# First layer's attention as one stage with its projections; leaner first norm, restacked expert weights, five score banks in the second layer's tail

## What was changed

`project_rope`, `attend` and `project_out` become one stage, `attend_wide`, without loops at run time. Work goes in 8 groups of 4 heads; chunks of the next group's projection, its transposes, its values and the previous group's output projection are jobs put between the attention items. Narrow and wide query tiles alternate. The gate is multiplied into `wo`, the clamps of the gates move into this stage, and 6 MB of expert weights are copied within device memory into one array, from which one DMA per tile loads them.

```diff
-ORDER = [0, 2, 4, 6, 7, 5, 3, 1]
+ORDERS = [[0, 4, 1, 5, 2, 6, 3, 7], [0, 7, 1, 6, 2, 5, 3, 4]]
 def start(core, ins, c, later):
+            for layer in range(LAYERS):
+                act.dma_start(wm[:, layer]..., ins[f"L{layer}_wmod"]).then_inc(loaded[layer], 16)
...
-            for gate, sgn, mag in (...):       # clamp of the gates, six operations each
+        norm(..., mod_ready=(scaled, SCALED), between=lambda dve: take_mod(dve, 0))
 def norm(...):
+            if i == 0 and between is not None:
+                between(dve)
-def project_rope(core, c, b, wqkv, rope, Qp, Kp, V):
-def attend(core, c, U, Qp, Kp, V, ctxT, q_orders, k_heads):
-def project_out(core, c, b, layer, units, ctxT, wo):
+def attend_wide(core, c, ins, wqkv, rope, wo, stacked):
+    U, HPG = 2, 4
+    GROUPS = B * H // HPG
+    tiles = [(G, a, i) for G in range(GROUPS) for a in range(HPG // U) for i in ORDERS[a]]
...
+    for k in range(TPB, CHUNKS):
+        n = (k // TPB - 1) * N + SPREAD * (k % TPB)
+        jobs[n] = ("project", k)
+        jobs[n + 6] = ("turn", k)
+        if k % 2:
+            jobs[n + 3] = ("values", k // 2)
+    for G in range(GROUPS):
+        for half in range(OUTS):
+            jobs[(G + 1) * N + SPREAD * 2 * (half + 1) + 3] = ("output", OUTS * G + half)
...
+        score = [s.psum(f"score{i}", [P, S]) for i in range(2)]
+        probT_ps = [s.psum(f"probT_ps{i}", [P, BANK]) for i in range(2)]
+        ctx_ps = s.psum("ctx_ps", [P, BANK])
+        side = s.psum("side", [P, BANK])
...
+            for G in range(GROUPS):            # sync: second order of the queries
+                for j, (t0, t1) in enumerate(PIECES):
+                    sp.wait_ge(t_read, G * TPB + t1)
+                    sp.dma_start(Qs[G % 2][0:HD0, ...], QK[G % 2][HD0:P, 0, ...]).then_inc(swapped[j], 16)
+                    sp.dma_start(Qs[G % 2][HD0:P, ...], QK[G % 2][0:HD0, 0, ...]).then_inc(swapped[j], 16)
+                if G == 1:
+                    stacked.stack(sp, ins)
...
+            def context(p, slice_no):          # tensor
+                if i < TPB // 2 and slice_no == 0:
+                    return
+                first = 0 if i < TPB // 2 else (i + 1) // U * slice_no
...
+            for n in range(TOTAL):             # tensor
+                if n < ITEMS:
+                    scores(n)
+                if n in jobs:
+                    wait_read(pe, ...)
+                    run(jobs[n])
+                ... inverse of an earlier tile, where it has no room beside probabilities
+                if 0 <= n - TURN < ITEMS:
+                    turn(n - TURN)
+                if 0 <= n - CONTEXT < ITEMS:
+                    context(*divmod(n - CONTEXT, U))
...
+            for n in range(TOTAL):             # vector
+                if tile_at(n, NORMALISE) is not None:
+                    normalise(tile_at(n, NORMALISE))
+                if n < ITEMS:
+                    row_max(n)
+                take_inverse(dve, dve.tensor_copy, n, 0)
+                if 0 <= n - TURN < ITEMS:
+                    evacuate(dve, dve.tensor_copy, n - TURN, 0)
+                kind, k = jobs.get(n, ("none", 0))
+                if kind == "project":
+                    rotate(k)
+                if kind == "output":
+                    add_output(k)
+                if tile_at(n, INVERT) is not None:
+                    invert(tile_at(n, INVERT))
...
+            for k in range(TPB, CHUNKS):       # gpsimd
+                rotate(k)
+                low_part(k)
...
+class Stacked:
+        self.rows = core.nc.dram_tensor("stacked", [NE, P, 3, FF], F32).ap()
+class Experts:
+    AHEAD = 4
+        sp.dma_start(self.ring[a][:], self.stacked.rows...[:, bass.ds(e, 1)]).then_inc(self.staged[a], 16)
 def sorted_experts(core, c, experts, r):
-                sp.dma_start(w_up[a][:], up(e)).then_inc(w_staged[a], 16)
-                sp.dma_start(w_up2[a][:], up2(e)).then_inc(w_staged[a], 16)
-                sp.dma_start(w_down[a][:], down(e)).then_inc(w_staged[a], 16)
+                    experts.load(sp, r, AHEAD * (it + 1) + k, k)
 def attend_narrow(core, c, w):
+        wider = [mx[SPARE][:, 0, :], mx[SPARE][:, 1, :]] + [st[(ALONE + i) % RINGS][:] for i in range(RINGS)]
+            return st[n % RINGS][:] if n < ALONE else wider[(n - ALONE) % len(wider)]
 def block0(core, c, ins, stacked):
-        for b in range(B):
-            project_rope(core, c, b, wqkv, rope, Qp, Kp, V)
-            attend(core, c, 2, Qp, Kp, V, ctxT, 2, 2)
-            project_out(core, c, b, 0, H // 2, ctxT, wo)
+        attend_wide(core, c, ins, wqkv, rope, wo, stacked)
...
+        shared_expert(core, c, w, 0, acc, ..., fetch=fetch)   # fetch loads the first four tiles' weights
+        sorted_experts(core, c, experts, r)
```

More of the change, by code:

```diff
@@ L184, in _ @@
+        norm(block, buffers, c, 0, SA, CA, x_ready=(x_in, 16), ident_ready=(made, 4), mod_ready=(scaled, SCALED),
+             between=lambda dve: take_mod(dve, 0))
         @block.vector
         def _(dve):
[L186 to L208, removed]
+            take_mod(dve, 1)
@@ L211, in norm_modulate @@
+            for layer in range(LAYERS):
+                dve.wait_ge(spread, layer + 1)
+                dve.tensor_copy(c.gate_b_all[:, layer], row_ps[layer][:])
 def norm_modulate(core, c, layer, shift, scale, zeros=None):
@@ L223, in norm_buffers, with norm @@
             [s.sem(f"centered{i}") for i in range(B)])
-def norm(block, buffers, c, layer, shift, scale, zeros=None, x_ready=None, ident_ready=None, mod_ready=None):
+def norm(block, buffers, c, layer, shift, scale, zeros=None, x_ready=None, ident_ready=None, mod_ready=None,
+         between=None):
     mod = c.mod[layer]
@@ L513, in turns @@
-        def turns(eng, item_tasks, tile_tasks):
-            for n in range(N):
-                steps(n, FIRST, item_tasks, tile_tasks)
-            with eng.Fori(1, LOOPS, 1) as it:
-                for n in range(N):
-                    steps(n, it, item_tasks, tile_tasks)
-            for n in range(N, N + NORMALISE + 1):
-                steps(n, LOOPS - 1, item_tasks, tile_tasks)
+        bank = {}
+        warm_banks = [score[i][:, k * BANK:(k + 1) * BANK] for i in range(2) for k in range(2)]
@@ new lines, in attend_wide, with wait_read @@
+        turn_banks = [side[:], probT_ps[0][:], probT_ps[1][:]]
+        for kind, kinds, banks in (("a", ("project", "values"), warm_banks), ("t", ("turn",), turn_banks)):
+            for n, job in enumerate([job for job in warm if job[0] in kinds]):
+                bank[job] = banks[n % len(banks)]
+        for job in queue:
+            bank[job] = side[:]
+        def wait_read(eng, job):
+            kind, k = job
+            eng.wait_ge({"project": rope_read, "values": v_read, "turn": t_read, "output": o_read}[kind], k + 1)
@@ L522, in _, with tile_at @@
+        def tile_at(n, lag):
+            p, rest = divmod(n - lag, U)
+            return p if rest == 0 and 0 <= p < len(tiles) else None
         @block.sync
         def _(sp):
[L524 to L531 removed]
@@ L540, in _ @@
         @block.tensor
         def _(pe):
-            def scores(it, n):
-                p, h = items[n]
-                a, i = tiles[p]
-                if n % (N // 2) == 0:
-                    pe.wait_ge(staged[a], (it + 1) * (16 * DMAS))
-                pe.wait_ge(exped, it * N + n + 1)
-                out = score[n % 2]
-                for order in range(q_orders):
-                    for k0 in range(0, width[p], BANK):
-                        k1 = min(k0 + BANK, width[p])
-                        pe.matmul(out[:, k0:k1], Qs[a][:, order, h, i * P:(i + 1) * P],
-                                  Ks[a][:, h if k_heads > 1 else 0, k0:k1], start=(order == 0),
-                                  stop=(order == q_orders - 1 and k1 < width[p]))
-                pe.matmul(out[:, i * P:width[p]], c.identb[:], c.causal[:], start=False,
-                          stop=True).then_inc(scored, 1)
@@ L558, in turn @@
-            def turn(it, n):
-                p, h = items[n]
-                pe.wait_ge(exped, it * N + n + 1 + 2)
-                for k in range(chunks[p]):
-                    m = first_chunk[n] + k
-                    pe.wait_ge(evac[m % 2], it * (n_chunks // 2) + m // 2 + 1)
-                    for j in range(4 * k, min(4 * k + 4, tiles[p][1] + 1)):
-                        last = pe.transpose(probT_ps[m % 2][:, (j % 4) * P:(j % 4 + 1) * P],
-                                            prob[n % 2][:, j * P:(j + 1) * P], c.identf[:])
-                    last.then_inc(t_done, 1)
@@ L570, in context, with project @@
-            def context(it, p, slice_no):
-                a, i = tiles[p]
-                if slice_no == 0:
-                    pe.wait_ge(ctx_done, it * TILES + p + 1)
-                    pe.wait_ge(inv_ready, it * TILES + p + 1)
-                    pe.transpose(ctx_ps[p % 2][:, 1, :], inv_b[p % 2][:].rearrange("p h d -> p (h d)"), c.identf[:])
```

(216 more changed lines are left out.)

520 lines of the change are left out of this document (212 added, 308 removed).

## The program it belongs to

```python
mod = (silu(L0_c) @ L0_wmod).reshape(2, 6, 1, 128)
sa, ca, ga, sb, cb, gb = (mod[:, j] for j in range(6))
ga = (2 * (ga >= 0) - 1) * maximum(abs(ga), 0.25)          # gb the same
h = layernorm(x) * (1 + ca) + sa
x = x + ga * attn0(h)      # 16 heads of 64, rope on q and k, causal softmax, output projection
h = layernorm(x) * (1 + cb) + sb
x = x + gb * ffn0(h)       # shared geglu expert + top-1 of 8 geglu experts, 128 -> 512 -> 128
# second layer: the same mod and norms,
x = x + ga * attn1(h)      # 16 heads of 8, low-rank parts added to the weights, causal softmax
x = x + gb * ffn1(h)       # expert-choice routing over 8 experts
```

## Where the time went without the edit

| | |
|---|---|
| median of 3 runs | 1362.44 us (1356.86 to 1364.23) |
| profiled execution | 1357.57 us, its span 1355.8 us |
| TensorE matmul busy | 1124.8 us, 83% |
| VectorE busy | 854.3 us, 63% |
| ScalarE busy | 688.2 us, 51% |
| GpSimd busy | 292.6 us, 22% |
| DMA | 79.68 MB, 59 GB/s over the span |
| mean granted TensorE clock | 0.926 of full speed |

### One profiled run, no edit

The page is one execution under the profiler, slowest core; times in us unless marked ns, Lnnn a source line. Parts: engine busy times, 40 slices in busy tenths (PEclk is TensorE's granted clock), DMA queues, the critical chain, the costliest instruction groups (busy, mean ns, idle before and its releaser), DMA issues. The chain is left out here.

```text
span 1355.8 us, 27290 instructions
## 1 busy us (share of the span) xinstructions
PE 1124.8 (83%) x9227; PEld 716.2 (53%) x9227; DVE 854.3 (63%) x1772; ACT 688.2 (51%) x1577; POOL 292.6 (22%) x304
## 2 busy tenths in 40 slices
PE   5977999999997799999967799667888888541797
PEld 4445766677443576667735688433333332231477
DVE  6975777777397577777743233579888783345243
ACT  2884666666288466666622111245776677420221
POOL 2860000000186000000012200562111121101672
PEclk8998999999999899999986899889999998765799
DMA  4004222320000322232002498121200000040242
GB/s 147 1 12 113 63 64 76 98 75 0 1 1 17 108 64 64 84 99 65 0 0 82 147 282 239 41 35 31 34 2 3 1 2 1 1 116 1 57 90 30
DMA packets 78181, 79.68 MB, mean 59 GB/s; under 512 B 9952, under 2 KB 61072, under 8 KB 77968
## 3 DMA queue, kind: packets, MB, share of 16 engines
q1 hardware_dynamic: 70288, 71.61, 18.8%
q0 software_dynamic: 4352, 5.38, 2.0%
q10 hardware_dynamic: 3456, 1.57, 0.4%
HBM read 34.22 MB, written 7.42 MB: 31 GB/s over the span
## 5 line engine op out<-in xcount | busy, mean ns | idle before, releaser
L609 DVE TENSOR_REDUCE negmax<-score 128x1 f32<-128x128 f32 (+7 forms) x256 | 193.8, 757 | 134.2 <-PE score L555 132.3
L642 ACT ACTIVATE prob<-score,negmax 128x128 f32<-128x128 f32 (+7 forms) x256 | 190.9, 746 | 67.5 <-DVE negmax L609 65.1
L1551 ACT ACTIVATE PT<-st 128x512 f32<-128x512 f32 (+3 forms) x384 | 163.0, 501 | 65.5 <-PE st L1453 63.9
L552 PE MATMUL score<-Ks,Qs 128*128 128x512 f16 (+3 forms) x768 | 171.8, 334 | 24.7 <-DMA Vs<-V 20.9
L397 POOL TENSOR_TENSOR turned<-by_cos,by_sin 128x256 f32<-128x256 f32 x128 | 112.7, 900 | 305.3 <-DVE by_sin L372 303.1
L582 PE MATMUL ctx_ps<-probT,Vs 128*64 128x128 f32 x2304 | 178.4, 283 | 0.0
L566 PE MATMUL probT_ps<-identf,prob 128*128 128x128 f32 x1152 | 171.2, 276 | 0.0
L1602 DVE TENSOR_REDUCE parts<-mx 128x2 f32<-128x1024 f32 (+3 forms) x160 | 137.3, 899 | 25.1 <-PE mx L1434 24.1
L598 ACT COPY probT<-probT_ps 128x128 f32<-128x128 f32 (+2 forms) x192 | 81.5, 424 | 125.1 <-PE probT_ps L566 125.0
L582 PEld LDWEIGHTS ctx_ps<-probT,Vs 128*64 128x64 f32 x2304 | 120.9, 136 | 39.1 <-issue 37.2
L566 PEld LDWEIGHTS probT_ps<-identf,prob 128*128 128x128 f32 x1152 | 124.0, 142 | 14.5 <-issue 2.1
(11 more groups left out here) (283 smaller groups left out, 1769.8 us busy)
## 6 DMA issues: line engine op xcount, KB each, us to landing
w_up<-L_ffn_W SPq DMA_DIRECT2D x48, 256.0 KB, 3.3
Qs<-Qp SPq DMA_DIRECT2D x16, 512.0 KB, 3.2
Qs<-Qp SPq DMA_DIRECT2D x32, 256.0 KB, 4.9
Ks<-Kp SPq DMA_DIRECT2D x16, 512.0 KB, 5.5
Vs<-V SPq DMA_DIRECT2D x16, 512.0 KB, 6.1
w_down<-L_ffn_W SPq DMA_DIRECT2D x24, 256.0 KB, 3.9
w_up<-L_ffn_w SPq DMA_DIRECT2D x8, 256.0 KB, 3.6
w_down<-L_ffn_w SPq DMA_DIRECT2D x8, 256.0 KB, 4.3
```

Source lines behind the costliest of these rows:

```text
L552: pe.matmul(out[:, k0:k1], Qs[a][:, order, h, i * P:(i + 1) * P], Ks[a][:, h if k_heads > 1 else 0, k0:k1], start=(order == 0), stop=(orde ...
L609: dve.tensor_reduce(negmax[:, n % 4:n % 4 + 1], score[n % 2][:, 0:width[p]], AX_X, ALU.max, negate=True).then_inc(maxed, 1)
L642: act.activation(prob[n % 2][:, 0:width[p]], score[n % 2][:, 0:width[p]], ACT.Exp, bias=negmax[:, n % 4:n % 4 + 1], accum_out=total[:, p % ...
L1551: act.activation(PT[e % RINGS][:, r, 0:width], st[n % RINGS][:, 0:width], ACT.Exp)\
```

## Expected

The prediction took TensorE to bound the first layer's attention stage, with projection and output overlapped. Savings of 50 us there, 3 in the first norm, 8 at the experts and 3 in the tail took 1362 to 1298 us, range 1278 to 1335.

## Timing with the edit

New time over old: 0.9689, so faster.

The kernel after takes 1318.62 us (median of 4 runs, 1315.32 to 1323.12) beside 1359.65 us of the kernel before: ratio 0.9689, 95% interval 0.9657 to 0.972. It is 41 us faster. The forecast was 1298 us, within 1278 to 1335: direction and range held, the middle lay 20.6 us too low, and of a gain of 64 us that was forecast 41 came.

A forecast was written before the change was run, and what follows sets the result against it.

The forecast's parts named there:

- TensorE as the bound of that stage: First layer's attention merged with projections and outputs: TensorE sets the time, 625 us instead of 675.
- attention keep its 487 us, less 22 us for saved switches between 128x128 and 128x64 matmuls, with 10 us for stalls: First layer's attention: TensorE work of 487 us stays; 64 narrow tiles save 0.34 us each, 22 us; stalls add 10.
- all projections, transposes and outputs, with the first chunks and the last output, at 150 us: Merged stage: projection 82 us, transposes 27, output projection 27, first eight chunks 8 more, filling and last output 6.
- VectorE as the danger, at 1380 us: Attention: row maxima wait behind rotations and copies, 0.35 us per item, 90 us; chance of slower by over 0.5%: 0.05.
- The first norm without the clamps of the gates, 3 us: First norm: the clamps, which ended at 26 us and held the stage's end, leave it, saving 3 us.
- Expert weights, 8 us of the 12.4 us of waits: Experts: one larger weight load per tile, first four fetched early, saves 8 of 12.4 us of waits.
- The second layer's tail, 3 us: Second layer's attention: five banks in the tail save 3 us.
- the 27 us by which the attention stage missed its forecast: First layer's attention with projections and outputs: forecast 625 us instead of 675, 50 us less.

## Review

### Why the prediction was right in direction and 20 us too hopeful

**The main cause of the gain** is that the first layer's projections, rotations and output projections no longer stand alone: they run among the attention items, where they cost only their time on TensorE. With the projections of seven of the eight groups of heads left out, the kernel fell from 1318.6 to 1213.7 us, 15.2 us a group, and attention between them took the same 61.15 us a group with or without them. Before, the two projection stages alone took some 77 and 74 us. In all, the stage before spent 190 us outside its 487 us of attention, and the same work costs 159 us in the kernel after: 30 us less, of which attention, 8 us longer, takes some back. The stage as a whole went from 676.7 to 654.0 us, 22.7 of the 42.3 us between the traces.

**The forecast took TensorE as the bound of that stage: right.** It is busy 628.85 us of 676.7 before and 628.50 of 654.0 after.

**The forecast had attention keep its 487 us, less 22 us for saved switches between 128x128 and 128x64 matmuls, with 10 us for stalls: this step failed.** It gave 475 us of attention in the stage; the trace has 495 (628.0 us of the stage behind its first chunks, less 133.3 of jobs), which is 8 us more than before instead of 12 less. It missed in two ways:

- The forecast took the saved switches as saved time. With the contexts of narrow tiles in two slices again, which brings 16 us of switches back, the kernel took 1320.9 us (ratio 0.9714 beside 0.9689), a few us more and not 16. The count was wrong too: the tile of one block had nothing in its first slice, so 48 tiles save switches, not 64.
- The forecast counted engines' busy time and left PSUM out. The kernel before has two banks for transposed probabilities and two for contexts, which hold the transposed inverses as well; the kernel after gives one of the context banks to the jobs and sends the inverses through the two probability banks. TensorE can't refill one before VectorE or ScalarE has copied it out, and VectorE's copy of 128x512 takes 0.69 us. In a kernel without the jobs, a third bank for the probabilities, with the attention's work and its order left as they were, took a group of 32 items from 61.15 to 58.4 us, 24 us in all (from 1187.9, worked out, to 1164.2 measured). That is most of the difference to an attention without stalls: 59.2 us a group before, less 2.0 for the switches, 57.2. The order of the query tiles isn't it: with the order of before the kernel took 1317.9 us. Nor is VectorE's rotation: without it attention kept its 61.15 us a group. The kernel before has two probability banks as well and shows no such waits; that the inverses sent through them make the difference, and not the one context bank, is argued from the code and was not tried alone.

The Trainium skill, PSUM — Partial Sum Buffer, section "PSUM bank collisions raise a hardware error", says that two engines may not access one bank in the same 32 partitions at once, whatever the columns, and its Specifications count 8 banks per partition. By that, a copy shuts TensorE out of the whole bank, and the layout of after (four banks of scores, two of probabilities, one context, one side) leaves none over. The kernel keeps to this by semaphores, and the trace agrees as far as it goes: a wide item's transposes start 0.1 us after the end of the copy before them (284.46 and 284.34 us). No run here lets the two meet in one bank.

**The forecast put all projections, transposes and outputs, with the first chunks and the last output, at 150 us: 9 us short.** The first chunks took 21.1 us and the last output 4.9, somewhat less than forecast; the other jobs took 133.3 instead of some 120, since a projection takes 0.95 us on average and a values job 0.92 rather than 0.86, a chunk's transposes 0.51 rather than 0.42, and an output job 1.84 rather than 1.7.

**The forecast named VectorE as the danger, at 1380 us, by row maxima that hold up the two score banks: the engine was right, the path was not.** In the kernel after, leaving all rotations of seven groups out didn't shorten attention (61.15 us a group). But with every job one item later the kernel took 1389.3 us. In a group TensorE then waited 7.6 us for inverses, since the rotation stood ahead of the inversion and its end set GpSimd to work beside it, and 3.8 us for the side bank, but only 0.3 us for the score banks. That 1389 lies near 1380 is luck. Which side of this risk a kernel falls on is decided by the place of 1.4 us within VectorE's stream.

**The first norm without the clamps of the gates, 3 us: right** by the traces (26.8 to 23.7 us); it wasn't tried alone. **Expert weights, 8 us of the 12.4 us of waits: near in size, partly by luck.** The 12.4 us counts one gap on both rows of TensorE, matmul and weight load. By the matmuls' rows the waits for expert weights fell from 7.6 to 2.0 us, 5.6 us: 3.7 of it is the first expert tile's wait ahead of the stage, whose weights are now fetched during the shared expert, and 1.9 fits the stage of those tiles, 2.1 us shorter. The three stages together became 8.6 us shorter; 1.5 us of the rest is a shorter wait for the router's weights (4.2 to 2.7 us), which the forecast did not have. All of this is read from the traces and wasn't tried alone. **The second layer's tail, 3 us: too small.** With three score banks to the end the kernel took 1326.5 us and its exponentials spanned 233.0 us in place of 224.7: some 8 us. These 5 us more hid part of the 27 us by which the attention stage missed its forecast.

So of the 42.3 us between the traces about 23 come from the overlap, 8 from the tail, 9 around the experts and 3 from the first norm, and some 24 us more are lost to the ring of two banks (an estimate from the kernels without jobs). Whether a layout with all jobs and a third bank is possible was not tried.

### What to carry to other kernels

When stages that were apart are merged, add up the PSUM banks as carefully as the engines' busy times: a bank given to a side job is taken from a double buffer, and the saved gaps are then waited out in it. Where TensorE bounds a stage, side work costs its TensorE time and no more, as long as nothing of it stands ahead of an instruction that TensorE waits for; check the place in each in-order stream, since a shift by one item cost 71 us here, part of it because it also set GpSimd to work beside a copy of VectorE's. A freed gap on the bounding engine is time only if the next instruction isn't waiting for a buffer.

### What the runs showed of the hardware

VectorE's copy that spreads the inverses (128x128 float32, within SBUF) took 226 to 228 ns in every one of its 128 runs before, where GpSimd has nothing to do in attention. In the kernel after, the 45 copies that no GpSimd instruction overlaps took 226 to 229 ns; the 83 others took 226 to 1185 ns, 531 in the median:

```profile
L617 DVE COPY inv_b<-inv x128: 226/272/1185, 51.6 to 670.4; 128x128 f32<-128x128 f32 x128
```

The Trainium skill, GPSIMD Engine Reference, section "Specifications", says that GpSimd shares its SBUF interfaces with VectorE, and that VectorE's instructions in a two-port mode or with two SBUF inputs contend with it. This copy has one SBUF input, so by that sentence it would be in a two-port mode, which the profile doesn't show; that only the copies beside GpSimd are slower, the trace does show. VectorE's row maxima, which read PSUM, kept their mean (757 ns before, 751 after). It cost attention nothing in the kernel after: with seven groups' rotations left out, all but one of the copies took 226 to 229 ns and attention still 61.15 us a group.
